# One decoder layer on one core: q parts written once and read six times, load order, and the context spectra computed beside the first score maxima

## The diff under test

Each q part is written to DRAM once, 128 x 512, instead of two or three times (parts 1 and 0); each of the six copies in the stack is then read by a transfer of its own, so that a batch's stack waits for six reads instead of three. On the load queue everything but batch 0's xT waits until that has landed, batch 0's bounce goes ahead of batch 1's xT, and the first row block of the DFT table is loaded apart, ahead of the rest. The context spectra are computed as DFT of (k Wq^T): `ctx_kT` makes k transposed with its bias by column, `ctx_kq` multiplies it by Wq transposed, and `ctx_z` transforms the product, so the four `ctx_kf` and their evictions do not exist; frequency 0 of k is a sum over time on VectorE. The four `ctx_z`, q and k of batch 1 and the first `max_rows` are placed behind seven of the 18 first units of maxima (`BESIDE`), and a warm-up matmul stands ahead of each of the 11 others. The warm-up ahead of the maxima has 12 matmuls instead of 8. The lines left out rename tiles and semaphores.

```diff
 }
-PE_ONCE = {5: [("ctx_kf", 0)], 7: [("ctx_z", 0)], 8: [("ctx_kf", 1)], 10: [("ctx_z", 1)], 18: [("ctx_kf", 2)],
-           20: [("ctx_z", 2)], 21: [("ctx_kf", 3)], 23: [("ctx_z", 3)],
-           86: [("w_turn", 0)], 87: [("w_turn", 1)], 88: [("w_turn", 2)]}
+PE_ONCE = {86: [("w_turn", 0)], 87: [("w_turn", 1)], 88: [("w_turn", 2)]}
 FREQ_TILES = {19: [0], 20: [1], 21: [2], 22: [3]}
...
-FIRST_JOBS = [("q", 0), ("k", 0), ("v", 0), ("ctx_k",), ("ctx_vT",), ("ctx_vo",), ("q", 1), ("k", 1)]
-START_JOBS = FIRST_JOBS + [("max_rows", 0)]
+FIRST_JOBS = [("q", 0), ("k", 0), ("ctx_kT",), ("ctx_vT",), ("v", 0), ("ctx_vo",), ("ctx_kq",)]
+BESIDE = {(0, 3): ("q", 1), (0, 5): ("ctx_z", 0), (0, 7): ("k", 1), (0, 9): ("ctx_z", 1), (1, 1): ("max_rows", 0),
+          (1, 3): ("ctx_z", 2), (1, 5): ("ctx_z", 3)}
+START_JOBS = FIRST_JOBS + list(BESIDE.values())
 TAIL_JOBS = [("freq_sum", B - 2), ("heads_out", B - 1, 1), ("attn_turn", B - 1), ("attn_proj", B - 1), ("inverse", 0), ("freq", B - 1),
              ("freq_sum", B - 1), ("inverse", 1)]
 DELAY_GROUPS = [range(B - 1), range(B - 1, B)]
 MISC = START_JOBS + [j for n in range(ALL_UNITS) for j in pe_jobs(n)] + TAIL_JOBS
 ORDER = {j: n for n, j in enumerate(MISC)}
-START_BANKS = [6, 7, 0, 1, 2, 5]
+START_BANKS = [6, 7, 0, 1, 2, 5, 0, 6, 1, 7, 2, 5, 6, 7]
 def misc_banks():
-    banks = [START_BANKS[n % 6] for n in range(len(START_JOBS))]
+    banks = START_BANKS[:]
     other, held = 6, None
...
         NR = len(Q_PART)
-        qdram = nc.dram_tensor("q_parts", [B, NR, D, NH, T], BF16, kind="Internal").ap()
+        qdram = nc.dram_tensor("q_parts", [B, 3, P, T], BF16, kind="Internal").ap()
         wdram = nc.dram_tensor("wrapped_weights", [B, T + P], F32, kind="Internal").ap()
...
                     sp.wait_ge((q1_made, q2_made, q3_made)[n], b + (n < 2))
-                r, k = Q_PART.index(n), Q_PART.count(n)
-                a, d = qpart[b % 2][n][:, :], qdram[b, r]
-                sp.dma_start(bass.AP(tensor=d.tensor, offset=d.offset, ap=[[T, P], [P * T, k], [1, T]]),
-                             bass.AP(tensor=a.tensor, offset=a.offset, ap=[a.ap[0], [0, k], [1, T]]))\
-                    .then_inc(q_in_dram[n], 16)
+                sp.dma_start(qdram[b, n], qpart[b % 2][n][:, :]).then_inc(q_in_dram[n], 16)
...
                 r, k = Q_PART.index(n), Q_PART.count(n)
-                sp.dma_start(qstack[b % 3][D * r:D * (r + k), :, :], qdram[b, r:r + k].rearrange("r d h q -> (r d) h q"))\
-                    .then_inc(q_landed[b % 3], 16)
+                d = qdram[b, n]
+                for i in range(r, r + k):
+                    sp.dma_start(qstack[b % 3][D * i:D * (i + 1), :, :], d.rearrange("(d h) t -> d h t", d=D))\
+                        .then_inc(q_landed[b % 3], 16)
...
                 sp.dma_start(row_bias[:, :, :], bass.AP(tensor=row_bias_in.tensor, offset=row_bias_in.offset,
-                                                        ap=[[0, P], [C, 3], [1, C]])).then_inc(s_bias, 16)
+                                                        ap=[[0, P], [C, 2], [1, C]])).then_inc(s_bias, 16)
             sp.dma_start(xT[:, 0, :], xT_in[:, 0:T]).then_inc(s_x[0], 16)
+            sp.wait_ge(s_x[0], 16)
             sp.dma_start(weights[:, :, :].rearrange("p w c -> p (w c)"), weights_in).then_inc(s_cw, 16)
             sp.dma_start(ctxT[:, :, :], ctxT_in).then_inc(s_cw, 16)
             sp.dma_start(col_bias[:, :], col_bias_in).then_inc(s_cw, 16)
+            bounce(0)
+            sp.dma_start(xT[:, 1, :], xT_in[:, T:2 * T]).then_inc(s_x[1], 16)
+            sp.dma_start(dft[:, 0, :], dft_in[0:P, :]).then_inc(s_dft0, 16)
             load_bias()
-            sp.dma_start(xT[:, 1, :], xT_in[:, T:2 * T]).then_inc(s_x[1], 16)
-            bounce(0)
-            bounce(1)
-            max_rows(0)
+            bounce(1, 0)
             max_rows(1)
...
                         .then_inc(freed(job), 1)
-                elif kind == "ctx_kf":
-                    b = job[1]
+                elif kind == "ctx_kT":
                     landed(act, job)
-                    if b >= 2:
-                        act.wait_ge(misc_filled, ORDER[("ctx_z", b - 2)] + 1)
-                    s.activation(kf0[:, b, 0:1], src[:, 0:1], ACT.Copy)
-                    s.activation(kfT[b % 2][:, :], src, ACT.Copy).then_inc(freed(job), 1)
+                    act.wait_ge(s_cw, 48)
+                    s.activation(ckT[:, :, :], src[:, 0:B * S2].rearrange("p (b s) -> p b s", b=B), ACT.Identity, bias=bk[:, 0:1])\
+                        .then_inc(freed(job), 1)
+                elif kind == "ctx_kq":
+                    landed(act, job)
+                    s.activation(kq[:, :, :], src[0:S2, :].rearrange("p (b c) -> p b c", b=B), ACT.Copy).then_inc(freed(job), 1)
                 elif kind == "ctx_z":
...
             side(("q", 0))
+            second_part(("q", 0))
             side(("k", 0))
-            second_part(("q", 0))
+            side(("ctx_kT",))
             second_part(("k", 0))
-            for job in (("v", 0), ("ctx_vT",), ("q", 1), ("k", 1)):
-                side(job)
-            second_part(("q", 1))
-            second_part(("k", 1))
+            side(("ctx_vT",))
+            side(("v", 0))
             side(("ctx_vo",))
-            act.dma_start(dft[:, :, :], dft_in.rearrange("(n p) f -> p n f", p=P)).then_inc(s_dft, 16)
+            side(("ctx_kq",))
+            act.dma_start(dft[:, 1:NT, :], dft_in[P:T, :].rearrange("(n p) f -> p n f", p=P)).then_inc(s_dft, 16)
             act.dma_start(xT[:, 2, :], xT_in[:, 2 * T:3 * T]).then_inc(s_x[2], 16)
             act.dma_start(x[:, :, :, :], x_in.rearrange("b (n p) c -> p b n c", p=P)).then_inc(s_xn, 16)
+            side(("q", 1))
+            second_part(("q", 1))
+            side(("ctx_z", 0))
+            side(("k", 1))
+            second_part(("k", 1))
+            side(("ctx_z", 1))
             side(("max_rows", 0))
+            side(("ctx_z", 2))
+            side(("ctx_z", 3))
             for n in range(AHEAD):
...
                     v.tensor_tensor(prod[:, :], src, zT[:, b, :], ALU.mult).then_inc(freed(job), 1)
-                elif kind == "ctx_k":
-                    landed(dve, job)
-                    dve.wait_ge(s_bias, 16)
-                    v.tensor_tensor(ctxk[:, :, :], src[0:S2, :].rearrange("p (b c) -> p b c", b=B), bk_b, ALU.add)\
-                        .then_inc(freed(job), 1)
...
                 .then_inc(wk6_made, 1)
-            v.memset(vT[:, :, 0:SHIFT_ROWS - S2], 0.0)
-            ins = v.memset(kf0[:, :, :], 0.0)
-            ins.then_inc(s_const, 1)
+            v.memset(vT[:, :, 0:SHIFT_ROWS - S2], 0.0).then_inc(s_const, 1)
+            dve.wait_ge(s_parts, 16)
+            side(("q", 0))
+            dve.wait_ge(q2_made, 1)
+            v.tensor_tensor(qpart[0][2][:, :], qrest[0][:, :], qpart[0][1][:, :], ALU.subtract).then_inc(q3_first, 1)
+            side(("k", 0))
+            k_last(0)
             for i in range(3):
                 v.memset(kstack[i][NS:NS + 32, :], 1.0)
-            dve.wait_ge(s_parts, 16)
-            side(("q", 0))
-            side(("k", 0))
-            dve.wait_ge(q2_made, 1)
-            v.tensor_tensor(qpart[0][2][:, :], qrest[0][:, :], qpart[0][1][:, :], ALU.subtract).then_inc(q3_first, 1)
-            k_last(0)
-            side(("q", 1))
-            side(("k", 1))
-            side(("ctx_k",))
-            k_last(1)
+            link(v.memset(kf0[:, :, :], 0.0))
+            dve.wait_ge(misc_free[BANK[ORDER[("ctx_kT",)]]], free_count(ORDER[("ctx_kT",)]))
+            v.tensor_reduce(kf0[:, :, 0], ckT[:, :, :], AX.X, ALU.add).then_inc(kf0_made, 1)
             def round_weights():
...
                     max_unit(*unit)
+                    if unit == (0, 6):
+                        side(("q", 1))
+                    if unit == (0, 10):
+                        side(("k", 1))
+                    if unit == (1, 2):
+                        k_last(1)
             for job in TAIL_JOBS[:4]:
...
                 if i == 0 and k % 2 == 0:
-                    pe.wait_ge(q_landed[b % 3], 48 * (b // 3 + 1))
+                    pe.wait_ge(q_landed[b % 3], 16 * NR * (b // 3 + 1))
                     pe.wait_ge(k_made, b + 1)
                 m = NMAX * k + i
                 if m >= 2:
                     pe.wait_ge(smax_read, m - 1)
+                if k < 2 and (k, i) in MAX_AT[-1] and (k, i) not in BESIDE:
+                    warm_up(3 + m % 2, 1)
                 for h in range(n):
...
                     pe.wait_ge(x1_made, job[1] + 1)
+                    pe.wait_ge(s_dft, 16)
                 for t in tiles:
...
                         if f == 0:
+                            pe.wait_ge(kf0_made, 1)
                             last = mm(misc[:, 0:1], kf0[:, job[1], :], bqT[:, :], start=False, stop=True)
-                elif kind == "ctx_k":
+                elif kind == "ctx_kT":
                     pe.wait_ge(s_cw, 48)
```

(41 more changed lines are left out.)

## What the kernel has to compute

```python
def attn(x):                                  # multi-query, 8 heads of 16, one k and v
    k, v = x @ Wk, x @ Wv
    q = einsum('btc,qcd->bqtd', x, Wq)
    wei = softmax(where(causal, einsum('bqtd,bsd->bqts', q, k) * C**-0.5, -inf))
    return einsum('bqts,bsd->btqd', wei, v).reshape(b, t, -1) @ Wp + bp

def xattn(x, ctx):                            # correlation by way of the spectrum
    q, k, v = x @ Wq + bq, pad(ctx @ Wk + bk), pad(ctx @ Wv + bv)      # over time, k and v to 512
    qf, kf = rfft(q), rfft(k)
    corr = irfft(qf.real * kf.real - 1j * qf.imag * kf.imag)
    w, delay = top_k(mean(corr, heads and channels), 12)
    return sum_k softmax(w)_k * roll(v, -delay_k) @ Wo + bo

def ffn(x):                                   # weights rounded to 4 bits, activations to 16
    up, gate = qdq(x @ W_up.T), qdq(x @ W_gate.T)
    return qdq(qdq(gate * sigmoid(gate)) * up) @ W_down.T

x = ln(x + attn(x)); x = ln(x + xattn(x, ctx)); x = ln(x + ffn(x))
```

## The kernel as it stood

| | |
|---|---|
| time, median of 3 runs | 268.63 us (267.63 to 270.5) |
| profiled execution: its own time | 268.1 us |
| span of its profile | 266.4 us |
| TensorE (PE) busy | 199.2 us, 75% |
| VectorE (DVE) busy | 186.1 us, 70% |
| ScalarE (ACT) busy | 141.3 us, 53% |
| chain of waits, by engine | PE 57%, DVE 27%, issue 9% |
| reduction of a unit of maxima (L735) | 88 of 638 ns mean |
| write of q parts to DRAM, 384 KB, issue to landing | 2.6 us |
| its read back, 384 KB | 4.9 us |
| load of dft, 1024 KB | 7.1 us |

### Its profile

How to read it: one execution, slowest core, us unless ns; L and a number is a source line. 1 busy time by engine, 2 the same in 40 slices (tenths; PEclk the granted TensorE clock), 3 DMA queues, 4 the chain that set the end, 5 groups by cost and what they waited for, 6 DMA issues and landing times.

```text
span 266.4 us, 3455 instructions
## 1 busy us (share of the span) xinstructions
PE 199.2 (75%) x1161; PEld 105.4 (40%) x1164; DVE 186.1 (70%) x419; ACT 141.3 (53%) x246; POOL 76.6 (29%) x106
## 2 busy tenths in 40 slices
PE   6968889989998999999968798635999600205980
PEld 2522434544654355644533523433444200102880
DVE  2558755574878757774673276796767999898992
ACT  2440055666766346643872201128698995797344
POOL 3020071222124502240225030054001489400083
PEclk9995579999999989998899989975799985555896
DMA  6579703044003630000000000200000000000013
GB/s 183 165 199 279 200 0 104 29 136 103 4 0 119 160 120 4 1 6 0 2 2 0 0 0 4 74 25 1 1 0 0 0 0 0 0 0 0 4 39 119
DMA packets 9585, 13.87 MB, mean 52 GB/s; under 512 B 956, under 2 KB 6556, under 8 KB 9184
## 3 DMA queue, kind: packets, MB, share of 16 engines
q1 hardware_dynamic: 8112, 11.21, 15.1%
q10 hardware_dynamic: 1456, 2.44, 3.2%
HBM read 9.35 MB, written 4.20 MB: 51 GB/s over the span
## 4 chain that ended last, share of the span: by engine, by line
PE 57%; DVE 27%; issue 9%; POOL 2%; DMA 2%; ACT 2%; ACTq 0%; POOLq 0%; DVEq 0%
PE ps L1097 7%; PE ps L1082 6%; PE ps L1107 6%; PE ps L1263 5%; DVE mneg L735 4%; PE ps L1275 4%; PE ps L1060 4%; DVE early_q L970 3%; PE ps L1181 3%; PE ps L1044 3%; PE ps L1098 2%; DVE stats L750 2%; DVE amax L965 2%; PE ps L1118 2%; DVE early_x L991 2%
## 5 line engine op out<-in xcount | busy, mean ns | idle before, releaser
L735 DVE TENSOR_REDUCE mneg<-ps 128x1 f32<-128x384 f32 (+3 forms) x88 | 54.2, 638 | 29.3 <-PE ps L1098 28.8
L531 ACT ACTIVATE early_p<-ps 128x384 f32<-128x384 f32 (+1 forms) x96 | 47.5, 526 | 35.1 <-PE ps L1060 21.9
L1097 PE MATMUL ps<-kstack,early_q 96*128 96x128 bf16 (+3 forms) x128 | 38.6, 338 | 7.1 <-DVE mneg L735 4.5
L487 POOL TENSOR_SCALAR_AFFINE_SELECT early_p<-early_p 128x512 f32<-128x512 f32 (+1 forms) x24 | 20.0, 834 | 61.6 <-ACT early_p L531 61.6
L1098 PE MATMUL ps<-maskb,identb 128*128 128x128 bf16 x128 | 27.9, 241 | 0.0
L1247 PE MATMUL ps<-ident,amax 128*128 128x128 f32 x10 | 3.6, 456 | 30.2 <-DVE amax L930 30.2
L1082 PE MATMUL ps<-early_p,vaug 128*32 128x512 f32 (+3 forms) x256 | 23.1, 457 | 1.4 <-POOL early_p L487 1.4
L1060 PE MATMUL ps<-early_q,kstack 99*128 99x512 bf16 (+1 forms) x64 | 23.1, 388 | 0.0
L1263 PE MATMUL ps<-early_z,wT 128*128 128x512 f32 x48 | 21.8, 607 | 1.6 <-ACT early_p L676 1.5
L1097 PEld LDWEIGHTS ps<-kstack,early_q 96*128 96x128 bf16 x128 | 13.4, 105 | 23.6 <-DVE mneg L735 14.9
L462 POOL TENSOR_SCALAR veps<-mv 128x4 f32<-128x4 f32 x12 | 4.2, 347 | 64.7 <-DVE mv L753 64.5
(11 more groups left out here) (172 smaller groups left out, 417.8 us busy)
## 6 DMA issues: line engine op xcount, KB each, us to landing
q_parts<-q SPq DMA_DIRECT2D x4, 384.0 KB, 2.6
early_q<-q_parts SPq DMA_DIRECT2D x4, 384.0 KB, 4.9
q_parts<-q SPq DMA_DIRECT2D x4, 256.0 KB, 2.2
early_q<-q_parts SPq DMA_DIRECT2D x4, 256.0 KB, 3.8
early_x<-in_dft_dram ACTq DMA_DIRECT2D x1, 1024.0 KB, 7.1
early_x<-in_idft_dram SPq DMA_DIRECT2D x1, 1024.0 KB, 6.5
out_dram<-early_z SPq DMA_DIRECT2D x4, 256.0 KB, 2.3
early_xT<-in_xT_dram SPq DMA_DIRECT2D x3, 256.0 KB, 4.1
```

The costliest lines, as they stand in the source:

```text
L487: g.affine_select(out=v, in_=v, compare_op=ALU.is_ge, fill=0.0, base=0, pattern=pattern, channel_multiplier=-1).then_inc(probs_ready, 1)
L531: s.activation(probs[:, n % RING, 0:w], ps[:, n % AHEAD, 0:w], ACT.Exp, scale=SCALE).then_inc(exp_done, 1)
L735: v.tensor_reduce(mneg[g][:, t, h:h + n], ps[:, 3 + m % 2, 0:n * w].rearrange("p (h s) -> p h s", h=n), AX.X, ALU.max, negate=True).then_i ...
L1097: mm(o, qstack[b % 3][0:NS, h0 + h, P * t:P * (t + 1)], kstack[b % 3][0:NS, 0:w], start=True, stop=False)
```

## Timing with the edit

New time over old: 1.0183, so slower.

| | before | after |
|---|---|---|
| time, median of 4 runs | 268.93 us (267.63 to 270.5) | 273.89 us (272.6 to 275.29) |
| ratio, 95% interval | | 1.0183 (1.0097 to 1.027) |
| profiled execution, span | 266.4 us | 271.0 us |
| first unit of maxima starts | 18.70 us | 19.43 us |
| first score unit starts | 33.65 us | 44.52 us |

The changed kernel is slower by 5.0 us. In the profiled executions the difference of 4.6 us divides, by the three marks, into +0.7 us ahead of the maxima, +10.1 us in the first maxima (14.95 to 25.09), -4.8 us in the stage of batch 0 (54.04 to 49.20), and -1.4 us in all that comes behind (178.7 to 177.3).

A forecast was written before the change was run, and what follows sets the result against it. Opening bound by batch 0's q bounce through DRAM, then TensorE and VectorE over the maxima, after 41 us TensorE alone. 268.6 - 2 - 6.5 + 2.5 = 262.6, plus 0.9 for slow clock: 263.5 us, range 258 to 270.

The forecast's parts named there:

- Term three: First maxima, 15.1 us before: added context transforms, batch 1's q and k and warm-ups make them 17 to 18, losing about 2.5 us.
- the gap ahead of the stretch: TensorE's 2.24 us wait for the last q part before the first maxima; forecast gone, favouring a higher clock for most maxima.
- 0.9 for slow clock in the stretch: First maxima: full clock not sure throughout, so some slow clock adds 0.9 us, taking 262.6 to 263.5 us.
- The forecast's way to a slower kernel: First maxima stay at half clock, TensorE needs about 30 us, losing 13 to 15, ending near 274; slower by over 1%: 0.15.
- Term one: Batch 0's q parts through DRAM: parts written once, other loads later; first maximum about 2 us earlier, despite six read issues.
- Term two: Batch 0's stage: ctx_kf pairs disappear (4.3 us), ctx_z pairs leave (4.2 us); 6.5 of 8.5 us counted as gained.

## Review

### Why the prediction was wrong

The forecast was 263.5 us, 2% faster, from three terms: 2 us gained in the bounce of the q parts, 6.5 us gained from the removed and moved context matmuls, 2.5 us given back in the first maxima. The kernel took 273.9 us, ratio 1.018.

**The main cause.** The stretch of first score maxima took 25.1 us instead of 15.0, 10.1 us more where 2.5 were forecast. 5.7 us of it are a collision that the forecast did not look for. GpSimd adds a bias to x in four instructions of 1.25 us, and VectorE splits the first row maxima in four 128x16 operations. Before the change those four took 0.17 to 0.18 us each and were done at 28.0 us, 4.8 us before the first addition, which had to wait for x. In the changed kernel x landed about 7 us sooner and the operations came up 3.45 us later, at 30.66 us, while the additions ran (29.46 to 34.39 us): three of them took 1.12, 1.18 and 1.19 us, each ending with an addition. TensorE stood still for 3.4 us, its granted clock fell from 1.00 to 0.50, and the rest of the stretch took 9.9 us. With only the additions moved away the operations took 0.17 us again, TensorE waited 0.4 us there, the clock stayed at 1.00, the same rest took 6.3 us, and the stretch, counted from its first warm-up, shrank from 25.3 to 19.6 us. The 5.7 us are low if anything, since that run spent 5.9 us at half clock at the start of the stretch, the changed kernel 3.2.

The collision is the largest single loss, and more than the 5.0 us of the whole, but not the only one: with it removed alone, the kernel was as slow as before the removal, for the reasons told at the end of this section.

**Term three, 2.5 us given back: the step that failed.** It measured 10.1 us. The inputs of the term were sound where nothing disturbed them: with the additions away, the loads later and batch 1's transfers reordered, the whole stretch ran at full clock and took 17.7 us, as forecast (17 to 18), with TensorE busy 15.1 us (forecast 15.3) and VectorE 13.1 (13.5). What was missing is that work moved to another time meets another engine's work there. A second, smaller miss lies in the same term: the forecast took the gap ahead of the stretch for gone, which grew from 2.24 to 3.59 us, and the clock then was 0.52 from 20.8 to 24.0 us, worth about 1.6 us by an estimate (half of the 3.2 us) where the forecast had allowed 0.9 for slow clock in the stretch. The forecast's way to a slower kernel gave 274 us, near the measured time, but by another route: it had the clock at half throughout. The rows show half clock for about 3 us at the start and 10 us at the end, with full clock between, and the second fall comes behind the standstill and goes with it. That this way came out near the measured time is luck. Leaving the four matmul pairs of the context's transform in the stage of batch 0 cut the stretch by only 2.5 us and gave 272.4 us, so the added work alone does not carry the loss. The eleven warm-ups in the stretch were not taken out in any run.

**Term one, 2 us gained in the bounce: wrong sign.** The first unit of maxima started 0.7 us later. The last read of the q parts was issued 1.4 us sooner (14.46 us instead of 15.82), but two megabytes of loads on ScalarE's queue had moved from 16.3 us to 13.1 us, ahead of that read, and shared the DMA engines with it (DMA share 1.00 from 14.80 to 19.20 us). TensorE's next instruction came 4.8 us after the issue of the read, and 2.9 us before the change. With those loads held back until the reads had landed it came after 2.7 us, and the stretch began 2.6 us sooner, 16.7 us instead of 19.2. The maxima then begin at about 17 us against 18.7 before the change, near the 2 us that were forecast, and the early loads took it away. How much of the 1.4 us is the smaller writes and how much the order of the loads was not separated.

**Term two, 6.5 us gained in the stage of batch 0: right in kind, 4.8 us in size.** From the first score unit to the first Fourier product it was 54.0 us before and 49.2 after. In it TensorE waited 2.6 us for batch 2's q, once, which it did not before; that alone is more than the 1.7 us missing. That the stage had become shorter than the way of q through GpSimd and SyncE's queue is argued, not tested.

**Why undoing one thing did little.** Moving the additions alone took 5.7 us out of the stretch and left the ratio at 1.018 (1.014 by the medians of all runs). In its trace the stage of batch 0 took 54.8 us instead of 49.2. The change has batch 1's third write and six reads behind the first row maxima on SyncE's queue, and TensorE now waited 1.4 us for them and 3.6 us for batch 2's q, with a low clock after each wait (0.68 over 5.2 us, 0.66 over 10 us). With additions moved and batch 1's third write and first five reads put ahead of the row maxima the ratio to the kernel before was 1.004 (1.000 to 1.008); with additions moved and the loads later, the order left as the change has it, 1.003 (0.999 to 1.007); with all three 1.002 (0.996 to 1.008). So beside the moved additions each of the two took most of the slowdown away, and both together show no more than one. With the third q part of batch 2 also made one slot sooner, and the additions out of its way, the kernel took 265.4 us against 267.8 before, ratio 0.986 (0.979 to 0.992), 0.991 by the medians of all runs. So 1 to 1.4% of the 2% that were forecast came out once these waits were eased. That last edit was not made to the kernel before, which had no such wait. How the last 2.6 us of waiting for batch 2's q would go was not tried either.

Two things stay open. With the loads held back alone the four runs went from 262.9 to 273.6 us; the slowest, the only one with a trace, had the collision, and whether the fastest escaped it is not shown. And mending the order alone was not tried.

### What to carry to other kernels

When work is moved in time, list for its old and its new place what every other engine does there; a few 0.2 us operations on the path can each cost the length of a neighbour's instruction. Where TensorE stands still, add the lower clock that may follow to the price (here 3.4 us of standstill, and 9.9 us instead of 6.3 for the work behind it). When a fix gives back less than its stage shows, look in the chain of waits for the next transfer that the stage behind it waits for, before doubting the fix.

### What the runs showed of the hardware

- A GpSimd addition with two SBUF inputs (128x512 float32, 1.25 us) held up VectorE operations for its whole length: both a float32 subtraction with two SBUF inputs and a cast to bfloat16, of 16 columns, took 1.1 to 1.2 us instead of 0.17. Between two additions just one such operation got through. A reduction of 512 columns from PSUM beside the same additions took 0.69 us, the same as without them (0.69). The Trainium skill, SBUF — State Buffer, section "Who interferes with whom", states this as a rule: a VectorE instruction with two SBUF inputs contends with a GpSimd instruction that reads SBUF, one in a two-port mode (a cast can be) contends with GpSimd and one of the two is blocked for the other's whole instruction, and a reduction never contends on this chip. The traces agree with it, with the numbers above; that the cast ran in such a mode is not seen in them.
- TensorE's granted clock fell from 1.00 (2.4 GHz) to 0.50 (1.2 GHz) after a standstill of 3.4 us, and TensorE, busy 9.3 of the next 9.9 us, ran through them at 0.51. Where the same job waited only 0.4 us, with the additions moved, it stayed at 1.00. The Trainium skill, TensorE: Matmul & The Clock Gate, Part 1, says that the clock follows how busy TensorE has been recently; the fall after the standstill agrees.
- Two megabytes issued on ScalarE's queue from about 1.3 us ahead of a 128 KB read on SyncE's queue held that read up. In four traces with these loads TensorE, which waited for the read, started 4.7 to 6.6 us after its issue; in four with the loads held back it was 2.7 to 3.0 us. The 128 KB write ahead of the read was not held up: 4.1 to 4.2 us from its issue to that of the read with the loads, 4.2 to 4.5 without.
